# A layer-norm, attention and feed-forward kernel: the projection stage unrolled, with x loaded ahead, layer-norm roots batched, and values stored without padding

### Which function is being tuned?

```python
xn = (x - mu) / jnp.sqrt(var + 1e-06) * ln_g + ln_b
qkv = xn @ w_qkv.T + b_qkv                      # 16 heads of 16
scores = jnp.einsum('bhqd,bhkd->bhqk', q, k) * scale      # causal
probs = jax.nn.softmax(scores / TEMP, axis=-1)            # TEMP = 0.1
gate = jnp.clip(sigmoid(xn @ w_ent.T + b_ent), 0.1, 2.0)  # one per query token
out = (probs * gate) @ v
x = layernorm(x + (out @ w_out.T + b_out) * 0.1)
x = layernorm(x + fp4_ffn(x))                   # gate, up, silu, down; block-wise fp4
```

### What does the change do?

All engines' loops of the projection are written out. x goes straight into the large buffer `attn` (which attention fills later), so no load waits for a buffer. Quads 0 to 6 each take the moments of two later quads, between the first two remainders, and the roots are done for one, two or four quads at once, between the last two remainders of quads 0, 1, 3, 5 and 6. V is kept and stored at its 256 columns, one DMA for a quad in place of four. In attention a group's v goes to a single staging buffer, from which GpSimd copies it into its padded place; the pads are all set to one at the start of attention. A value load waits for the copy before it.

```diff
-    v_d = nc.dram_tensor("v_padded", [B * NG, P, KT, GH * 32], F32, kind="Internal").ap()
+    v_d = nc.dram_tensor("v_gated", [B, P, KT, H], F32, kind="Internal").ap()
...
+STATS = {0: (2, 3), 1: (4, 5), 2: (6, 7), 3: (8, 9), 4: (10, 11), 5: (12, 13), 6: (14, 15)}
+BATCHES = ((0, 1), (1, 2), (2, 4), (4, 6), (6, 10), (10, 14), (14, 16))
...
-        xin = sb("xin", [P, 2, TT, H])
-        stats = sb("stats", [P, TT, 6])
-        mv = sb("mv", [P, TT, 2])
-        work = [sb("rw0", [P, TT]), sb("rw1", [P, TT]), sb("rw2", [P, TT], I32)]
-        rstd = sb("rstd", [P, 2, TT])
-        nmr = sb("nmr", [P, 2, TT])
+        stats = sb("stats", [P, TOK // P, 6])
+        mv = sb("mv", [P, TOK // P, 2])
+        work = [sb("rw0", [P, TOK // P]), sb("rw1", [P, TOK // P]), sb("rw2", [P, TOK // P], I32)]
+        rstd = sb("rstd", [P, TOK // P])
+        nmr = sb("nmr", [P, TOK // P])
...
-        vp = sb("vp", [P, 2, TT, NH, 32])
+        vp = sb("vp", [P, 2, TT, H])
...
-                def store_v(n, u, b):
-
-                    sp.wait_ge(v_gated, TT * (n + 1))
-                    for g in range(NG):
-                        sp.dma_start(
-                            v_d[bass.ds(b * NG + g, 1), :, u * TT:(u + 1) * TT, :].rearrange("o p t c -> (o p) t c"),
-                            vp[:, u, :, g * GH:(g + 1) * GH, :].rearrange("p t h c -> p t (h c)")
-                        ).then_inc(v_out[u], 16)
...
+                for n in range(2, 6):
+                    load(n)
+                for n in range(NQ):
+                    if n:
+                        store_v(n - 1)
...
+                    for m in (2 * n + 6, 2 * n + 7):
+                        if m < NQ:
+                            load(m)
...
-                def moments(n, q, u):
-                    dve.wait_ge(x_in[u], q * 16 + 16)
-
-                    if before(n, 1):
-                        wait_apart(dve, norm_ready, n, fence)
-                    for t in range(TT):
-                        dve.bn_stats(stats[:, t, :], xin[:, u, t, :]).then_inc(stats_done, 1)
...
-                def aggregate(n, q, u):
-                    wait_apart(dve, stats_done, TT * n + TT, fence)
-                    for t in range(TT):
-                        dve.bn_aggr(mv[:, t, :], stats[:, t, :]).then_inc(step, 1)
...
+                def moments(n):
+                    dve.wait_ge(x_in[n], 16)
+                    for t in range(TT * n, TT * (n + 1)):
+                        dve.bn_stats(stats[:, t, :], attn[:, t]).then_inc(stats_done, 1)
+
+                def aggregate(n):
+                    dve.wait_ge(stats_done, TT * (n + 1))
+                    for t in range(TT * n, TT * (n + 1)):
+                        dve.bn_aggr(mv[:, t, :], stats[:, t, :]).then_inc(mean_done, 1)
+
+                def factors(i):
+                    lo, hi = (TT * n for n in BATCHES[i])
+                    dve.wait_ge(mean_done, hi)
+                    ch = Chain(dve, root_step, ROOT_LINKS * i)
+                    inverse_root(dve, ch, mv[:, lo:hi, 1], 1e-6, [w[:, lo:hi] for w in work], rstd[:, lo:hi])
+                    dve.scalar_tensor_tensor(out=nmr[:, lo:hi], in0=mv[:, lo:hi, 0], scalar=-1.0, in1=rstd[:, lo:hi],
                                              op0=ALU.mult, op1=ALU.mult).then_inc(norm_ready, 1)
-                    assert ch.n == links
...
-                def body(n, q, u=None):
-                    u = n % 2 if u is None else u
-                    ahead = behind(n, 2)
-                    if before(n, 1):
-                        gates(n - 1, 1 - u)
-                    if ahead:
-                        moments(n + 2, q + 1, u)
-                    rest_of(n, u, 0)
-                    if ahead:
-                        aggregate(n + 2, q + 1, u)
-                    rest_of(n, u, 1)
-                    if ahead:
-                        factors(n + 2, q + 1, u)
-                    for ft in range(2, FT):
-                        rest_of(n, u, ft)
-                    if before(n, 2):
-
-                        dve.wait_ge(v_out[u], q * (16 * V_DMAS))
+                def values(n, t):
+                    u = n % 2
+                    dve.wait_ge(v_ps, TT * n + t + 1)
+                    dve.tensor_tensor(vp[:, u, t], ps[V_BANK + t % 2][:, 0:H], bv[:], ALU.add).then_inc(v_ready, 1)
+
+                for n in (0, 1):
+                    moments(n)
+                    aggregate(n)
+                    factors(n)
+                dve.wait_ge(w_in, 16 * 7)
+                for n in range(NQ):
+                    if n:
+                        gates(n - 1)
+                    rest_of(n, 0)
+                    for m in STATS.get(n, ()):
+                        moments(m)
+                    rest_of(n, 1)
+                    for m in STATS.get(n, ()):
+                        aggregate(m)
+                    rest_of(n, 2)
+                    if n in STATS and STATS[n][-1] + 1 == BATCHES[batch_of(STATS[n][-1])][1]:
+                        factors(batch_of(STATS[n][-1]))
+                    rest_of(n, 3)
+                    if n >= 2:
+
+                        dve.wait_ge(v_out[n % 2], n // 2 * 16)
                     for t in range(TT):
-                        dve.wait_ge(v_ps, TT * n + t + 1)
-                        dve.tensor_tensor(vp[:, u, t, :, 0:HD],
-                                          ps[V_BANK + t % 2][:, 0:H].rearrange("p (h d) -> p h d", d=HD),
-                                          bv[:].rearrange("p (h d) -> p h d", d=HD), ALU.add).then_inc(v_ready, 1)
-
-                for n in (0, 1):
-                    moments(n, 0, n)
-                    aggregate(n, 0, n)
-                    factors(n, 0, n)
-                dve.wait_ge(w_in, 16 * 7)
-                dve.wait_ge(filled, 4)
-                run(dve, body)
-                gates(NQ - 1, 1)
+                        values(n, t)
+                gates(NQ - 1)
...
-                def norm(n, u):
-                    if before(n, 2):
+                def norm(n):
+                    if n >= 2:
 
                         pool.wait_ge(xT_ps, KH * (n - 1))
-                    wait_apart(pool, norm_ready, n + 1, fence)
+                    pool.wait_ge(norm_ready, batch_of(n) + 1)
                     for t in range(TT):
-                        pool.tensor_scalar(xn[:, u, t], xin[:, u, t], rstd[:, u, t:t + 1], nmr[:, u, t:t + 1],
+                        a = TT * n + t
+                        pool.tensor_scalar(xn[:, n % 2, t], attn[:, a], rstd[:, a:a + 1], nmr[:, a:a + 1],
                                            ALU.mult, ALU.add).then_inc(xn_ready, 1)
...
         vg = sb("vg", [P, NG, KT, GH * 32])
+        vraw = sb("vraw", [P, KT, GH * HD])
...
-        v_in = [sem(f"v_in{g}") for g in range(NG)]
+        v_in = sem("v_in")
+        v_spread = sem("v_spread")
...
-                    sp.dma_start(vg[:, g], v_d[bass.ds(groups(b, k, 1), 1)].rearrange("o p t c -> (o p) t c")
-                                 ).then_inc(v_in[g], 16)
+                    if not first(b, k):
+
+                        sp.wait_ge(v_spread, groups(b, k, 1))
+                    sp.dma_start(vraw[:],
+                                 v_d[bass.ds(b + k // NG, 1), :, :, g * GH * HD:(g + 1) * GH * HD].rearrange("o p t c -> (o p) t c")
+                                 ).then_inc(v_in, 16)
...
-                        pe.wait_ge(v_in[g], rounds(b, k, 16))
+                        pe.wait_ge(v_spread, groups(b, k, 1, 1))
...
+                fence = sem("pool_fence2")
+
+                def spread_values(b, k):
+
+                    wait_apart(pool, v_in, groups(b, k, 16, 16), fence)
+                    if not isinstance(b, int) or k >= NG:
+                        wait_apart(pool, pv_done, groups(b, k - NG, NSTEP, RING + NSTEP), fence)
+                    pool.tensor_copy(vg[:, k % NG].rearrange("p t (j c) -> p t j c", j=GH)[:, :, :, 0:HD],
+                                     vraw[:].rearrange("p t (j d) -> p t j d", d=HD)).then_inc(v_spread, 1)
...
+                for g in range(NG):
+                    pool.memset(vg[:, g].rearrange("p t (j c) -> p t j c", j=GH)[:, :, :, HD:], 1.0).then_inc(ones, 1)
...
+                for k in range(NG - 1):
+                    spread_values(0, k)
...
                 def group(b, k, left):
                     n = part(b, k)
+                    if not isinstance(b, int) or b == 0:
+                        spread_values(b, k + NG - 1)
```

More of the change, by code:

```diff
@@ L176, in load_packed @@
             sp.dma_start(dst[r * HD:(r + 1) * HD], src).then_inc(env["qk_in"][g], 16)
+STATS = {0: (2, 3), 1: (4, 5), 2: (6, 7), 3: (8, 9), 4: (10, 11), 5: (12, 13), 6: (14, 15)}
+BATCHES = ((0, 1), (1, 2), (2, 4), (4, 6), (6, 10), (10, 14), (14, 16))
 def project(nc, env):
     x_q, qk_d, v_d = env["x_q"], env["qk_d"], env["v_d"]
-    ident = env["ident"]
+    ident, attn = env["ident"], env["attn"]
     FT = 2 * NH * HD // P
@@ L216, in project @@
         w_in = sem("w_in")
```

(175 more changed lines are left out.)

### What does the profiler show before the change?

The page is one execution under the profiler, slowest core; times in us unless marked ns, Lnnn a source line. Parts: engine busy times, 40 slices in busy tenths (PEclk is TensorE's granted clock), DMA queues, the critical chain, the costliest instruction groups (busy, mean ns, idle before and its releaser), DMA issues. The chain is left out here.

```text
span 2003.4 us, 40944 instructions
## 1 busy us (share of the span) xinstructions
PE 1866.4 (93%) x10820; PEld 996.3 (50%) x10820; DVE 1572.9 (79%) x4744; ACT 1047.1 (52%) x2217; POOL 534.6 (27%) x553
## 2 busy tenths in 40 slices
PE   7888779999999999999999999967999999999997
PEld 4455414444444434344344344335777777777765
DVE  7767568887978878788788788527888888888875
ACT  3444406676766667666666667743433433343331
POOL 5666520000000000000000000023555465555543
PEclk9989959999999999999999999989999999999998
DMA  5977792343443525253444432010010001001000
GB/s 166 256 196 206 213 199 44 61 71 64 68 70 62 86 46 86 46 86 61 71 65 66 70 62 44 2 40 11 11 43 21 21 21 42 21 21 42 10 11 32
DMA packets 129326, 140.98 MB, mean 70 GB/s; under 512 B 15840, under 2 KB 99936, under 8 KB 129120
## 3 DMA queue, kind: packets, MB, share of 16 engines
q1 hardware_dynamic: 129120, 138.53, 32.8%
HBM read 87.37 MB, written 50.33 MB: 69 GB/s over the span
## 5 line engine op out<-in xcount | busy, mean ns | idle before, releaser
L797 ACT ACTIVATE pt<-st 128x512 f32<-128x512 f32 (+3 forms) x1536 | 661.5, 494 | 380.9 <-PE st L722 296.4
L852 DVE CUSTOM_DVE_ANT_0 masked<-mx,future 128x384 bf16<-128x384 f32 (+3 forms) x1024 | 467.3, 486 | 113.5 <-PE mx L696 110.4
L719 PE MATMUL st<-qp,kp 99*128 99x512 bf16 (+3 forms) x1536 | 506.3, 336 | 29.2 <-issue 22.9
L696 PE MATMUL mx<-kp,qp 96*128 96x512 bf16 (+3 forms) x1536 | 517.6, 342 | 15.9 <-DVEq L956 9.2
L857 DVE TENSOR_REDUCE mxc<-mx 128x1 f32<-128x512 f32 x512 | 318.5, 682 | 61.1 <-PE mx L696 52.5
L737 PE MATMUL oo<-pt,vg 128*32 128x512 f32 (+3 forms) x3072 | 329.3, 501 | 0.2
L719 PEld LDWEIGHTS st<-qp,kp 99*128 99x128 bf16 x1536 | 150.8, 98 | 283.6 <-ACT pt L797 200.0
L696 PEld LDWEIGHTS mx<-kp,qp 96*128 96x128 bf16 x1536 | 152.3, 99 | 207.4 <-DVE mxc L852 62.8
L722 PE MATMUL st<-identb,future 128*128 128x128 bf16 x1024 | 222.9, 224 | 0.0
L833 POOL TENSOR_TENSOR wy<-wraw,winv 128x160 f32<-128x160 f32 x28 | 12.8, 458 | 743.4 <-DVE winv L923 743.4
L1222 PE MATMUL psum<-wdT,hT 128*128 128x256 f32 (+1 forms) x768 | 190.7, 390 | 0.0
(11 more groups left out here) (119 smaller groups left out, 2228.3 us busy)
## 6 DMA issues: line engine op xcount, KB each, us to landing
qk_parts<-parts SPq DMA_DIRECT2D x128, 192.0 KB, 3.0
qp<-qk_parts SPq DMA_DIRECT2D x192, 128.0 KB, 4.1
kp<-qk_parts SPq DMA_DIRECT2D x192, 128.0 KB, 6.6
v_padded<-vp SPq DMA_DIRECT2D x64, 256.0 KB, 4.0
vg<-v_padded SPq DMA_DIRECT2D x32, 512.0 KB, 8.8
xin<-in_x SPq DMA_DIRECT2D x16, 512.0 KB, 4.3
xres<-in_x SPq DMA_DIRECT2D x16, 512.0 KB, 4.2
out<-x SPq DMA_DIRECT2D x16, 512.0 KB, 3.2
```

What stands on the lines that cost most here:

```text
L696: pe.matmul(MX[i % BANKS][:, 0:w], qp[g][0:ROWS, j, qt * P:(qt + 1) * P], kp[g][0:ROWS, j, k0:k0 + w], start=True, stop=True).then_inc(pie ...
L719: mm = pe.matmul(bank[:, 0:w], kp[g][0:ROWS + MROWS, j, kt * P:(kt + 1) * P], qp[g][0:ROWS + MROWS, j, q0:q0 + w], start=True, stop=not diag)
L797: act.activation(pt[:, s % RING, j, 0:w], ST[i % BANKS][:, 0:w], ACT.Exp, scale=EXP_SCALE).then_inc(exp_done, 1)
L852: red = dve.tensor_tensor_reduce(out=masked[:, i % BANKS, 0:w], in0=src, in1=future[:, QUAD - w:], scale=1.0, scalar=MASKED, op0=ALU.add, ...
```

### What were the times without the change?

| what | before |
|---|---|
| time, median of 3 runs (lowest, highest) | 2004.91 us (2002.25, 2006.08) |
| span of the profiled execution | 2003.4 us |
| TensorE / VectorE / ScalarE / GpSimd busy | 93% / 79% / 52% / 27% |
| projection | 0 to about 250 us |
| moments, 64 operations in the projection | 22.4 us |
| gated value store | 64 DMAs of 256 KB |
| value load of attention | 32 DMAs of 512 KB, 8.8 us to landing |
| GpSimd's memsets of kp at the start of attention | 13.86 us from 254.65 us |

### What did the forecast say?

In the projection TensorE has the most work, but late VectorE also limits the middle quads. The terms sum as 2004.9 - 25 - 1 + 2 + 2 = 1983 us; it predicted 1982 us, between 1970 and 1994 us.

### What happened to the run time?

Slower: a run takes 7.6% more time than it did.

The changed kernel takes 2157.14 us (median of 4 runs, 2146.62 to 2160.83) beside 2005.49 us for the kernel before: a ratio of 1.0759, with a 95% interval of 1.0731 to 1.0787. It was forecast at 1982 us.

The account below looks back on a forecast made before the run.

Parts of the forecast that it names:

- inside attention the copies lie a group ahead; disturbing VectorE may cost 2 us in all: In attention: GpSimd's value copies run a group ahead of need, and disturbing VectorE adds 2 us in all.
- -25 us for the later quads: Projection, quads 7 to 15: without moments or roots they run at about 11.4 us, not 15.0; seven quads gain 25 us.
- nothing for the first seven: Projection: quads 1, 3, 5, 6 lose about 1.5 us each, quads 2, 4 win about 2.5 each; nothing in sum.
- -1 us at the end of the stage: End of the projection: smaller value stores, one for four, end the stage perhaps 1 us sooner.
- 2 us up to the first scores: Start of attention: four value loads wait for GpSimd's copies on the queue that issues the maxima; 2 us later.
- The strongest way to a slower time: Attention: 28 later copies each hold VectorE up 1 us, first scores come 8 us later; 2016 us; chance of slower 0.06.

### Why was the prediction wrong?

The forecast was 1982 us, faster; the kernel became 7.6% slower (ratio 1.0759, 1.0731 to 1.0787).

**The step that failed: "inside attention the copies lie a group ahead; disturbing VectorE may cost 2 us in all".** It asked only when the copied values are needed (three groups later, so never late) and not what stands behind the copy in GpSimd's program. There stands the product for the weights that ScalarE reads in the middle of the same group. The copy waits for a value load that is issued behind twelve loads of q and k; so the product waits too, ScalarE waits 126.2 us for it in 28 groups (not at all before), and TensorE waits for ScalarE. VectorE, which goes on with ScalarE's result, waits 80.1 us for that (not at all before). A group takes 37.88 us in place of 32.29, and over 27 groups that is 150.9 us, nearly all of the 155 us by which the time from the first scores on grew. It is shown from three sides: with the copy behind the weight products the kernel took 1994.9 us; with the copy left in front but the load issued behind one load in place of twelve, 1993.8 us; with nothing but that wait put into the kernel before, 2159.3 us beside 2001.6 us.

**Term by term.** The forecast added up -25 us for the later quads, nothing for the first seven, -1 us at the end of the stage, 2 us up to the first scores and 2 us for attention; this gives 1983 us, and no reason is given for the 1982 us that was named. The traces show 0.8 us for a later first quad, 12.7 us for quads 0 to 6, -22.2 us for quads 7 to 13, -2.4 us from the last value products to the start of attention, 6.2 us from there to the first scores, and 155.0 us for what follows: together the 150 us by which the span grew. With the last term as it was forecast the sum would be 2002 us: above the stated range too, but not slower than before.

**It could be estimated from the trace of before.** There the value load of a group was issued at 660.42 us and the page gives 8.8 us to landing, so it was in at about 669.2 us; the product ran at 662.23 us, and ScalarE read it at 665.69 us. Put the copy (0.61 us, as measured after) and the product (0.46 us) behind the landing, and by this estimate ScalarE can go on at 670.3 us: 4.6 us late, 28 times, 129 us. The measured wait is 4.5 us a group. The loss of 5.6 us a group is larger, because TensorE is also slower behind the wait: in each group it stands idle 3.7 us longer, and it is busy 1.9 us longer with the same matmuls. In the group shown its granted clock is 0.81 and 0.85 in the 10 us behind the gap, a mean of time at 2.4 and at 1.2 GHz, and a matmul of 512 columns takes 0.63 us for a while in place of 0.38 us. The Trainium skill, "TensorE: Matmul & The Clock Gate", section "HAM oscillation — how this bites in real kernels", describes a loop in which the wait for a DMA in each round puts TensorE's clock back. Here the wait is for ScalarE, and the mean granted clock over 27 groups, 0.92 in place of 0.98, agrees with it.

**The strongest way to a slower time had the wrong mechanism.** It let each copy hold up VectorE by 1 us and came to 2016 us. Copies that run beside VectorE were not what cost time: with all copies and small loads in place and only the order changed, a group takes 32.12 us, no more than before. The 8 us that it allowed for late first scores did not come as a loss: these ran 5.0 us sooner than before, although the queue gave back 6.2 us of the 11.2 us by which attention began sooner, since it waited for a copy before it issued the maxima.

**The gain of the projection was right in mechanism and too large in size.** Quads 7 to 13 took 11.9 us each, forecast 11.4, and gained 22.2 us of the 25. But the first seven quads were forecast to cost nothing in sum and lost 12.7 us. Quads with a batched root were put at about 1.5 us more than the 15.0 us of before, some 16.5 us, and quads 1, 3 and 5 took 18.8 to 18.9 us, quad 6 17.7 us; quad 0, which also takes two quads' moments and a root, was left out of the sum and took 16.4 us in place of 12.8. The root of 5.06 us in quad 3 stands ahead of the last remainder and of the value sums, so TensorE waits 4.58 us, and its clock falls behind the wait. The last value products start 8.7 us sooner and not 25. The new projection alone gave 1994.7 us (ratio 0.9974, 0.9956 to 0.9992). With the copy behind the weight products and the root moved behind the value sums the kernel took 1975.7 us (ratio 0.9878, 0.9857 to 0.9900), 15 to 19 us less than with the root in its place, which shows that the place of the root held most of the missing gain.

### What carries over to other kernels?

When work with a wait is put on an engine that is idle most of the time, ask what stands behind it in that engine's program and who reads that, not only when its own result is needed: GpSimd was 26% busy here, and one wait in the wrong place, put alone into the kernel before, cost 8.0%. A long wait of such an engine (981 us for the value loads) says nothing by itself; look for the new line in which a busy engine waits for it. Put the waiting work behind the urgent work, or issue its load ahead of the bulk: the Trainium skill, "DMA: Bandwidth & Descriptors", section "Rules for kernel authors", says to issue a DMA early and wait on its semaphore late, and here either half by itself, the load issued sooner or the wait placed later, removed the loss.

### What did the runs show that had not been expected?

The same load of 256 KB lands in a median of 4.2 us behind one load and 8.2 us behind twelve, so its place in the queue costs about as much as the load. Halving the bytes of the value load, from 512 KB in pieces of 4 KB per partition to 256 KB in pieces of 256 bytes, hardly moved its time to landing behind the same twelve loads: 8.8 us and 8.2 us.

In the group shown TensorE waited 3.1 us for ScalarE (3.8 us in the mean of 28), and behind it the granted clock was 0.81 to 0.85 over 10 us. Over the 27 groups a third of the loss, 1.9 of 5.6 us a group, was not waiting but slower matmuls.

One short step of the root takes about 1.00 us and the steps behind it 0.16 to 0.26 us, in the kernel before as in the changed one. In each of the quads looked at, the long step began while GpSimd was making a part of q and k, and ended with it; which of the steps it is differs from quad to quad. In quad 3 after, GpSimd's operation lasts from 72.48 to 73.65 us and the step from 72.67 to 73.67 us. Why the two end together was not tested.
